# Attention: three small pieces of a head's work moved between the eight steps of its slot

### What does this kernel compute?

```
top_u = L // 5                                   # 409 of 2048
_, top_idx = top_k(norm(Q, axis=2), top_u)
Q_sel = take_along_axis(Q, top_idx)
scores = einsum('bud,bld->bul', Q_sel, K) / hd ** 0.5
attn = softmax(scores, axis=-1)
out_sel = einsum('bul,bld->bud', attn, V)
out_full = zeros(BH, L, hd).at[.., top_idx].set(out_sel)
```

### What does the change do?

The transposition of the queries (`QUERIES_AT`) moves from k = 0 to k = 2, on TensorE and on ScalarE, which copies it. The copy of the output by ScalarE moves from k = 2 to k = 3 (`TAKE_AT`; `OUT_AT` stays for VectorE's `queries_again`). The transposition of the output moves from k = 5, ahead of the weighing, to the end of k = 4. One of the chunks for the maxima moves from k = 4 to k = 6, where the row maxima are now transposed ahead of the chunks. VectorE's `divide` stands behind the chunk of k = 4.

```diff
--- before.py
+++ after.py
@@ -1078,12 +1078,13 @@
     HALF = L // 2
     QUARTER = L // 4
     EARLY = 3
-    QUERIES_AT = 0
+    QUERIES_AT = 2
     OUT_AT = 2
+    TAKE_AT = 3
     GATHER_AT = 4
-    TURN_AT = 5
+    TURN_AT = 4
     ROWS_AT = 6
-    CHUNKS_AT = {0: ((1, 3), (1, 4)), 2: ((1, 5), (1, 6)), 4: ((2, 0), (2, 1)), 6: ((2, 2),)}
+    CHUNKS_AT = {0: ((1, 3), (1, 4)), 2: ((1, 5), (1, 6)), 4: ((2, 0),), 6: ((2, 1), (2, 2))}
     with ExitStack() as stack:
         m = Memory(nc, stack)
         q_split, q_cut, q_turned = (early[k] for k in ("q_split", "q_cut", "q_turned"))
@@ -1306,11 +1307,11 @@
                     for k in range(STEPS):
                         if k == GATHER_AT and has(i, 1):
                             top_rows(i + 1)
-                        for n, (d, c) in enumerate(CHUNKS_AT.get(k, ())):
-                            if n == 1 and k == GATHER_AT and has(i, -1):
-                                divide(i - 1, 1 - u, stored_before(i, u, -1))
+                        for d, c in CHUNKS_AT.get(k, ()):
                             if has(i, d):
                                 max_chunk(i + d, (u + d) % 2, c)
+                        if k == TURN_AT and has(i, -1):
+                            divide(i - 1, 1 - u, stored_before(i, u, -1))
                         if k == OUT_AT and has(i, 1):
                             queries_again(i + 1, 1 - u)
 
@@ -1356,7 +1357,7 @@
                         exponentials(i, k)
                         if k == QUERIES_AT and has(i, 2):
                             take_queries(i + 2, u)
-                        if k == OUT_AT and has(i, -1):
+                        if k == TAKE_AT and has(i, -1):
                             take_output(i - 1)
                         if k == ROWS_AT and has(i, 1):
                             take_top(i + 1, 1 - u)
@@ -1471,8 +1472,6 @@
                 def slot(i, u):
                     for k in range(STEPS):
                         scores(i, u, k, in_turn(i, u, 0))
-                        if k == TURN_AT and has(i, -1):
-                            turn_output(i - 1)
                         if k == 1 and has(i, -1):
                             for c in (STEPS - 2, STEPS - 1):
                                 weigh(i - 1, 1 - u, c, None)
@@ -1483,11 +1482,13 @@
                             turn_queries(i + 2, u)
                         if k == GATHER_AT and has(i, 1):
                             gather_last(i + 1)
+                        if k == ROWS_AT and has(i, 1):
+                            rows(i + 1)
                         for d, c in CHUNKS_AT.get(k, ()):
                             if has(i, d):
                                 scores_for_max(i + d, (u + d) % 2, c, in_turn(i, u, d))
-                        if k == ROWS_AT and has(i, 1):
-                            rows(i + 1)
+                        if k == TURN_AT and has(i, -1):
+                            turn_output(i - 1)
 
                 def last():
                     for k in (STEPS - 2, STEPS - 1):
```

### What did one profiled run look like?

The page is one execution under the profiler, slowest core; times in us unless marked ns, Lnnn a source line. Parts: engine busy times, 40 slices in busy tenths (PEclk is TensorE's granted clock), DMA queues, the critical chain, the costliest instruction groups (busy, mean ns, idle before and its releaser), DMA issues.

```text
span 3367.2 us, 49966 instructions
## 1 busy us (share of the span) xinstructions
PE 3183.8 (95%) x16684; PEld 1480.8 (44%) x16684; DVE 2577.8 (77%) x3945; ACT 1107.2 (33%) x1538; POOL 1532.3 (46%) x1358
## 2 busy tenths in 40 slices
PE   7989998799999999999589999999999999999998
PEld 3544454323333333333145555555555555555554
DVE  4647887666666666666289998999899989999896
ACT  6852122155666666666211111111111111111111
POOL 3431124345556555654244445444444444444542
PEclk9999999889999999999799999999999999999999
DMA  6756557645233233322200010001000010000000
GB/s 238 263 182 201 159 150 207 179 122 180 78 108 105 77 104 107 82 76 74 86 26 29 30 33 31 28 28 32 30 31 28 31 31 31 28 31 31 31 19 16
DMA packets 203479, 282.17 MB, mean 84 GB/s; under 512 B 59896, under 2 KB 115576, under 8 KB 202632
## 3 DMA queue, kind: packets, MB, share of 16 engines
q1 hardware_dynamic: 187016, 274.41, 26.2%
q0 software_dynamic: 16384, 6.76, 1.2%
HBM read 169.36 MB, written 111.70 MB: 83 GB/s over the span
## 4 chain that ended last, share of the span: by engine, by line
PE 48%; DVE 1%; issue 1%; POOL 1%; DMA 0%; ACT 0%; SPq 0%; POOLq 0%; DVEq 0%
PE f_u L1944 4%; PE f_g L1945 4%; PE f_u L1945 4%; PE f_g L1944 4%; PE f_u L1946 4%; PE f_g L1946 4%; PE f_d L1967 4%; PE f_d L1968 4%; PE f_d L1966 4%; PE f_t L1956 2%; PE f_w L1923 2%; PE f_w L1924 2%; PE f_w L1925 2%; PE f_t L1932 1%; PE f_w L1917 1%
## 5 line engine op out<-in xcount | busy, mean ns | idle before, releaser
L1252 DVE TENSOR_REDUCE top<-ps_max 128x1 f32<-128x1024 f32 x384 | 460.7, 1221 | 225.5 <-PE ps_max L1397 113.5
L1340 ACT ACTIVATE p<-ps_exp,p_bias 128x820 f32<-128x820 f32 x512 | 483.0, 943 | 373.3 <-PE ps_exp L1435 299.3
L1217 POOL DMA_INDIRECT o_d<-o_rows,chosen x256 | 249.0, 973 | 348.3 <-DVE o_rows L1287 278.5
L1446 PE MATMUL ps_out<-p,v_tok 128*33 128x410 f32 x2048 | 403.5, 515 | 0.0
L1877 ACT ACTIVATE silu<-f_g 128x512 f32<-128x512 f32 (+1 forms) x192 | 107.8, 561 | 798.1 <-PE f_u L1946 798.1
L1435 PE MATMUL ps_exp<-q_exp,k_exp 98*128 98x410 f16 x1024 | 268.3, 344 | 45.2 <-ACT p L1340 30.7
L442 POOL DMA_INDIRECT q_sel<-q_d,chosen x256 | 246.0, 961 | 91.5 <-issue 63.5
L1944 PE MATMUL f_g<-gu,xT_hi 128*128 128x512 f16 (+1 forms) x768 | 277.5, 361 | 1.0 <-DVE xT_lo L1682 1.0
L1944 PE MATMUL f_u<-gu,xT_hi 128*128 128x512 f16 (+1 forms) x768 | 277.5, 361 | 0.0
L1945 PE MATMUL f_u<-gu,xT_hi 128*128 128x512 f16 (+1 forms) x768 | 277.5, 361 | 0.0
L1946 PE MATMUL f_u<-gu,xT_lo 128*128 128x512 f16 (+1 forms) x768 | 277.5, 361 | 0.0
(11 more groups left out here) (244 smaller groups left out, 6546.6 us busy)
## 6 DMA issues: line engine op xcount, KB each, us to landing
k_max<-k_d SPq DMA_DIRECT2D x192, 128.0 KB
k_exp<-k_d SPq DMA_DIRECT2D x192, 128.0 KB
v_d<-v SPq DMA_DIRECT2D x16, 1056.0 KB
v_tok<-v_d SPq DMA_DIRECT2D x64, 264.0 KB
x<-in_x SPq DMA_DIRECT2D x16, 1024.0 KB, 9.0
q_d<-q SPq DMA_DIRECT2D x16, 1024.0 KB, 4.3
a_in<-o_d SPq DMA_DIRECT2D x64, 256.0 KB, 2.6
f_x<-in_x SPq DMA_DIRECT2D x64, 256.0 KB, 2.6
```

The lines of the kernel that those rows point to most:

```text
L1217: pool.indirect_dma_start(o_rows, bass.IndirectOffsetOnAxis(ap=con["chosen"][0:n, t, h:h + 1], axis=0), o_rows_of[u][0:n, t, :], None).the ...
L1252: ve.tensor_reduce(top[:, t, half:half + 1], ps[:, :, :].rearrange("p a n -> p (a n)"), AX.X, ALU.max, negate=True).then_inc(max_done, 1)
L1340: act.activation(p32[k % PB][:, :, :], ps_exp[:, :, 0:NQ], ACT.Exp, bias=con["p_bias"][:, 0:1], scale=scale).then_inc(p_done, 1)
L1446: last = pe.matmul(ps_out[at:at + VCOLS, 0:NQ], v_tok[u][:, t, :], p32[k % PB][:, s, :], start=k == 0, stop=k == STEPS - 1)
```

### How fast was the old version?

| | before |
|---|---|
| time, median of 3 (lowest to highest) | 3369.03 us (3366.22 to 3372.05) |
| the profiled execution: its time, its span | 3368.99 us, 3367.2 us |
| TensorE busy, whole span | 3183.8 us (95%) |
| VectorE busy, whole span | 2577.8 us (77%) |
| ScalarE busy, whole span | 1107.2 us (33%) |
| 1100 to 1400 us, inside the attention's loop: TensorE, VectorE, ScalarE busy | 287.04, 197.73, 181.72 us of 300 |
| ScalarE's exponential, one of 512 | 943 ns |
| ScalarE's copy of the output, one | 504 ns |

### What happened to the run time?

The kernel now needs 2.9% more time.

The kernel after the change took 3466.26 us (median of 8 runs, 3459.33 to 3472.69), the kernel before beside it 3369.37 us (8 runs, 3365.90 to 3373.64): a ratio of 1.0287, 95% interval 1.0273 to 1.0302, or 97 us more. The profiled execution of after had a span of 3466.3 us, 99.1 us over that of before.

A forecast was written before the change was run, and what follows sets the result against it. TensorE, busy nearly throughout and working in order, was taken to bound the attention loop. Per slot 1.50 - 0.34 + 0.04 + 0.03 + 0.19, about 1.4 us, 63 times, adds 89 us; predicted 3457 us, range 3432 to 3478.

The forecast's parts named there:

- The main cause: Fourth step of a slot: first weighing waits for the last head's output copy, TensorE idle 1.5 us in 63 slots.
- Nothing gives it back: Rest of each slot after the fourth step's wait: no later work recovers the 1.5 us of TensorE standing still.
- The gain of the output's turn: Sixth step: without the output's transposition it shortens from 2.29 us to the fourth step's 1.95, saving 0.34 us.
- The moved small pieces: Output's turn replacing a chunk in the fifth step, queries' turn in the third, second chunk in the seventh: 0.04, 0.03, 0.19 us.

### Why was the prediction right, and what it left out?

The prediction was 3457 us, 3432 to 3478; measured were 3466.26 us, 97 us more than the kernel before where 88 were forecast. The main cause of the outcome is the one it named, TensorE standing still for a copy that now comes too late. One cost was missing from it, and some luck brought the sum near: what it did count came to 80 us and not to 88, which hid a third of the missing 24.

**The main cause.** TensorE's first weighing of a head with its values writes the bank `ps_out`, so it waits until ScalarE has copied the last head's output out of it. The change moves this copy from behind the third exponential of a slot to behind the fourth. The fourth exponential itself needs the scores that TensorE computes just ahead of that weighing, so TensorE stands still for one exponential and one copy. Forecast were 1.50 us a slot; the trace shows an idle time of 1.49 us ahead of that weighing (called a stand here) in each of 63 slots, 93.5 us in all, where the kernel before had none. The step with the stand went from 1.95 to 3.51 us. With the move of the copy made alone in the kernel before, the kernel took 3519.24 us against 3395.75 on the same chip, with the same 93.5 us. With all else of the change kept and the copy back in the third step, it took 3391.83 and 3390.45 us (the second with the output copied ahead of the queries). So the rest of the change carries none of the loss on that chip.

**Nothing gives it back.** The prediction said that no later piece of the slot makes the stand good. This held in the measurement that it was made for: the fifth step took 1.56 us before and after, and with the gains and costs of the other moved pieces a slot without a fall of the clock grew by 1.28 us, where the sum had 1.42. It does not hold everywhere. On two other chips the kernel before takes 3395 us. Its trace on one of them has a fifth step that is 0.64 us longer, in the kernel after that extra time was gone, and the same change cost 80 us there.

**The gain of the output's turn**, forecast as 0.34 us, came in full: the sixth step went from 2.29 to 1.95 us.

**The moved small pieces**, forecast as 0.04 us in the fifth step, 0.03 in the third and 0.19 in the seventh, came out at 0, -0.01 and 0.13 us. Together they were put at 0.26 us and came to 0.12; why they cost less is not shown.

**The term that was missing** is TensorE's clock. Its price was nowhere in the sum, which took every matmul behind the stand at full speed. In the profile of after the granted clock falls from 1.00 to 0.50 at a stand in 16 of the 63 slots, and the weighing takes up to 2.95 us for 1.57. A slot with a fall is 17.41 us long and one without 15.90, so this is 24 us. The Trainium skill, "TensorE: Matmul & The Clock Gate", Part 1, says of the clock that "the default state is throttled, and activity releases the throttle", with levels of 1.2 and 2.4 GHz. On the levels the trace agrees, with 0.50 and 1.00 of full speed granted. That the stand brings the falls is shown: all 16 long weighings come behind one, and so do 20 in a second trace of the kernel after, which has one more in its first slot, as the kernel before has. The copy moved alone brought 38 of them, and the kernels without a stand, or with one of 0.32 us, have none outside the first slot. Which stands bring one is open.

In the sum: 1.28 us net a slot, 80 us over 62 slots, and 24 us of clock are 103 us between the first and the last copy of an output. Less the 5.5 us by which the profiled execution of after reached the first copy earlier, and with 1 us more behind the last, they are the 99 us between the two spans.

### What carries over to other kernels?

In a loop where two engines hand work to each other, look at what each piece stands behind in its engine's order, and not only at how busy the engines are: a copy of 0.5 us cost 1.5 us in every slot, because it was put behind an exponential that waited for the very engine that waited for the copy. When an accumulator has one buffer, its copy belongs ahead of any work that needs results of the step that will write it again. And where TensorE gets a new stand, count the clock too: here its 24 us added a quarter to the 93.5 us of idle time.

### What did the runs show of the hardware?

- TensorE at 100% granted clock lost it behind stands of 1.49 us, though it was busy 89% of the time from 860 to 1580 us (641.5 of 720). It happened behind 16 and 20 of 63 stands in two traces of the kernel after, and behind 38 of 63 with the copy alone moved. In the last two slots of that trace the clock was still 0.50 at the second weighing behind the stand (2.46 and 2.95 us for 1.57). What picks them, and why the third case has twice as many, was not found. Behind stands of 0.32 us it did not happen in a whole trace.
- One and the same program, the kernel before, took 3369 us on one chip and 3395 on two others. In the one trace of it from these two, the difference is mainly in one place. ScalarE takes up TensorE's scores of the fifth step 0.64 us late in the slot looked at, and VectorE takes up TensorE's gathered maxima of the same step 0.55 us late (median of 52 slots); the two start within 0.04 us of each other. It is so in most slots, but not in the first four measured (14.45 to 14.54 us) nor in the last few (14.38 to 14.66). Where TensorE stood 0.32 us just ahead, the lateness was smaller (a fifth step of 1.91 us), and behind 1.49 us it was gone (1.56). What holds the results up, no row shows; this stays open.
